# Layer norms in two halves: normalise, transpose and modulate by token pairs through two PSUM banks, with two unread products behind them in place of four

## The chip, the cores and the metric

One Trainium2 chip, one of its cores. The metric is the device time of one execution of the whole program in microseconds (us), the median of the runs. VectorE (DVE), ScalarE (ACT), TensorE (PE), GpSimd (POOL) and SyncE (SP) each run their own instruction stream in order and wait for one another by semaphores.

## What is computed

Two transformer layers over 8 sequences of 512 tokens with 128 features, float32. In each layer a layer norm, scaled and shifted by a row of modulation (one per sequence), stands ahead of the token mixer and ahead of the feed-forward part:

```
for layer in (0, 1):
    sa, ca, ga, sb, cb, gb = modulation(c)            # per sequence
    h = layernorm(x) * (1 + ca) + sa
    x = x + ga * mixer(h)      # layer 0: causal attention, 16 heads of 8; layer 1: gated delta net, 12 heads
    h = layernorm(x) * (1 + cb) + sb
    x = x + gb * ffn(h)        # layer 0: top 2 of 8 experts; layer 1: dense, 512 wide
```

## The kernel before

A loop over the 8 sequences (`Fori(0, NB)`) runs in every engine's stream; the order of the work within an iteration is written out by hand, in lists of stages (`pe_stages`, `act_stages`, `dve_stages`, `pool_stages`) for the delta net and in plain order elsewhere. The 512 tokens are NT = 4 tiles of 128 (tokens on partitions, features along the row). Semaphores count up over the whole run: `at(b, signal, k)` is the k-th count of iteration b, with the counts of one iteration in `IN_ROW`.

There are four norms in an iteration, numbered k. **k = 1** stands ahead of the experts, **k = 2** ahead of the delta net, **k = 4** (`LEAVE`, the leaving norm) ahead of the dense feed-forward part, and **k = 3** (`ENTER[1]`, the entry norm) is the first norm of the next sequence, which is worked on ahead of time, in the last chunk of the delta net. k = 0 is the same entry norm for the first sequence, ahead of the loop.

Each goes the same way through four engines. `statistics` (VectorE) makes means and variances of all four tiles; `deviation` (ScalarE, lines 1551 to 1555) makes the reciprocal deviation `rstd`. `normalise` (VectorE, line 1142) writes `xn` in four instructions of 128x128 and then raises `ln_xn` once. `transpose_norm` (TensorE, lines 511 to 515) waits for that, transposes the four tiles into one PSUM bank, `ln_bank` (bank 0), and raises `ln_ps` once. `modulate` (VectorE, line 1147) waits for that, reads the whole bank in one 128x512 instruction, scales and shifts it into `h_t` (for the entry norms into `h_0`), and raises `h_ready`. The products that read the result wait for `h_ready`: the router (line 680) at k = 1, the gate inputs (line 725) at k = 2, the second router (line 1053) at the leaving norm.

Around three of the norms TensorE's `layer_norm` (lines 575 to 580) issues products that nobody reads, `keep_warm(bank, n)` (line 509, 128x512 in bfloat16): 22, 24 or 2 ahead of the transposes, and 4 between the transposes and the wait for `h_ready`.

The entry norm in the loop has none of these. TensorE's list there reads: the last chunk's `levels`, `enter_norm` (the four transposes), `gate_first` and `gate` (the gate products, line 943, which read `h_t` of the current sequence), `enter_qkv` (lines 520 to 528, the first readers of `h_0`), then `key_part` and `query_part` (the state products, line 952) and the rest of the chunk. VectorE's list reads `enter_stats`, `rms`, `enter_norm`, `enter_h` (modulate), `scale`, `enter_qkv`. After `enter_qkv` ScalarE copies out queries and keys (`qkf`), POOL splits them into parts (lines 1856 to 1864), and SyncE's queue takes them to memory and back as stacks (lines 1991 and 2000); the first two scores of the next sequence, issued just ahead of the leaving norm (lines 1048 and 1049), wait for these stacks. At the leaving norm VectorE's next work behind modulate are row maxima of these scores (line 1171) and the routing (from line 1489).

Of the kernel before, what the change touches and what calls it, by code (L numbers as in the profile page):

```python
# [8 lines left out]
ALU = mybir.AluOpType  # L9
# [3 lines left out]
P = 128  # L13
MASKED = -1.0e30
ENTER, LEAVE = (0, 3), 4
# [4 lines left out]
    "x_in": 16, "b2_gated": 1, "bp_gated": 1, "x_biased": 1, "w_in": 32, "wc_in": 64, "gates_in": 16, "v_pads": 1, "xin_free": 1, "x_done": 1, "out_sent": 16,  # L20
    "ln_var": 4, "ln_rstd": 4, "ln_xn": 4, "ln_ps": 4, "h_ready": 4, "dve_step": 215, "act_step": 21, "pool_step": 0,
    "qk_ps": 2, "qk_f": 2, "qk_parts": 6, "rest_made": 4, "v_ps": 1, "v_ready": 1, "parts_out_q": 144, "parts_out_k": 144, "stacks_in_low": 32, "stacks_in_high": 32, "s_ps": 22,
# [15 lines left out]
def at(b, signal, k, ahead=0):  # L38

    return b * IN_ROW[signal.name] + ahead * IN_ROW[signal.name] + k  # L40
# [7 lines left out]
def adaln_two_layers(nc, L0_attn_x, L0_attn_w_qkv, L0_attn_b_qkv, L0_attn_w_proj, L0_attn_b_proj, L0_ffn_W1, L0_ffn_b1,  # L48
# [4 lines left out]
    NB, T, D = L0_attn_x.shape  # L53
# [28 lines left out]
    with ExitStack() as ctx:  # L82
# [223 lines left out]

        ln_bank = PS[0]
        qk_banks, v_bank = PS[0:2], PS[2]
# [185 lines left out]
        def _(pe):  # L494
# [16 lines left out]
            def transpose_norm(b, k):  # L511
                pe.wait_ge(ln_xn, at(b, ln_xn, k + 1))
                for t in range(NT):
                    last = tr(ln_bank[:, t * P:(t + 1) * P], xn[:, t, :], ident[:, :])
                last.then_inc(ln_ps, 1)

# [3 lines left out]
            def enter_qkv(b, ahead):  # L520
                pe.wait_ge(h_ready, at(b, h_ready, ENTER[ahead] + 1))
                if ahead:
                    pe.wait_ge(gate_ready, at(b, gate_ready, NG * (NT - 1)))
                for i in range(2):
                    mm(qk_banks[i][:, :], wqkv[:, i * D:(i + 1) * D], h_0, start=True, stop=True).then_inc(qk_ps, 1)
                for t in range(NT):
                    last = mm(v_bank[:, t * D:(t + 1) * D], h_0[:, t * P:(t + 1) * P], wqkv[:, 2 * D:3 * D], start=True, stop=True)
                last.then_inc(v_ps, 1)
# [43 lines left out]
            with pe.Fori(0, NB) as b:  # L572
                lowers = [0]

                def layer_norm(k):
                    bank, n = {1: (7, 22), 2: (5, 24), LEAVE: (7, 2)}[k]
                    keep_warm(bank, n)
                    transpose_norm(b, k)
                    keep_warm(bank, 4)
                    pe.wait_ge(h_ready, at(b, h_ready, k + 1))  # L580

# [376 lines left out]
                def key_part(c):  # L958

                    pe.wait_ge(s_ready, at(b, s_ready, 2 * c + 1))  # L960
                    if c + 1 == NT:
                        pe.wait_ge(h_ready, at(b, h_ready, ENTER[1] + 1))
                    pe.wait_ge(lv_sb, at(b, lv_sb, L_SB * (c + 1)))
# [111 lines left out]
        def _(dve):  # L1075
# [63 lines left out]
            def normalise(b, k, src):  # L1139
                dve.wait_ge(ln_rstd, at(b, ln_rstd, k + 1))  # L1140
                for t in range(NT):
                    last = V.tensor_scalar(xn[:, t, :], src[:, t, :], mv[:, 0, t:t + 1], rstd[:, t:t + 1], ALU.subtract, ALU.mult)
                last.then_inc(ln_xn, 1)

            def modulate(b, k, dst, mod):
                dve.wait_ge(ln_ps, at(b, ln_ps, k + 1))
                V.tensor_scalar(dst, ln_bank[:, :], mod[:, 1:2], mod[:, 0:1], ALU.mult, ALU.add).then_inc(h_ready, 1)

# [660 lines left out]
        def _(pool):  # L1809
# [82 lines left out]
            with pool.Fori(0, NB) as b:  # L1892
# [3 lines left out]
                pool.wait_ge(bp_gated, at(b, bp_gated, 1))  # L1896
                pool.wait_ge(ln_xn, at(b, ln_xn, 1))
                G.tensor_tensor(xin[:, :, :], xin[:, :, :], gated[:, 0, :].unsqueeze(1).to_broadcast([P, NT, D]), ALU.add).then_inc(x_biased, 1)
# [191 lines left out]
```

## Time and profile before

| | |
|---|---|
| median of 3 runs | 2789.67 us (2787.68 to 2790.66) |
| the profiled execution's own time | 2795.61 us |
| its span, first to last instruction | 2793.9 us |
| mean granted clock of TensorE | 0.961 |
| busy: TensorE / VectorE / ScalarE / POOL | 87% / 64% / 52% / 30% |

In timeline rows the columns are start and length in us from the span's start, engine, line of the kernel, operation, what is written from what, the shape and the count; in brackets stands the engine's idle time ahead of the row and what ended it. PEld is TensorE's loading of weights, which overlaps its products. A product of float32 operands shows as two records, a transpose as one. The ends of TensorE's records are modelled.

### The profile page before, as it was taken

The numbers are of one execution on the slowest core, as the hardware profiler recorded it, in microseconds if no ns is written. First come the engines' busy times: TensorE is split into PE (matmuls) and PEld (weight loads), VectorE is DVE, ScalarE is ACT, GpSimd is POOL, SyncE is SP. The second block draws the span as 40 slices with busy tenths as digits, with TensorE's granted clock in tenths as the row PEclk, the third lists the DMA queues.
The fourth block names the chain that finished last, engine by engine and source line by source line (L and its number), as shares of the span: only waits on it lengthen the run. The fifth ranks groups of instructions, "written<-read, shape, count | busy, mean of one in ns | idle before, by whom it ended". The sixth has DMA issues, their size and how long they took to land.

```text
span 2793.9 us, 65708 instructions
## 1 busy us (share of the span) xinstructions
PE 2440.6 (87%) x24090; PEld 1704.2 (61%) x24299; DVE 1793.1 (64%) x4697; ACT 1453.6 (52%) x3129; POOL 824.7 (30%) x581
## 2 busy tenths in 40 slices
PE   3898989899898988989889898898988989889997
PEld 2456755477554875547755577555774567655675
DVE  3467764777737766378664786557765678646776
ACT  0465534755448543385434754447544574446643
POOL 3045210552106511065100552015420253204521
PEclk8999999999999989999899998999999999999999
DMA  8201131010310103101130011300132011220113
GB/s 276 81 3 20 16 100 73 4 22 13 104 69 10 19 14 115 55 12 19 22 128 32 13 19 44 132 5 16 16 101 78 1 19 19 95 78 2 20 16 99
DMA packets 226986, 138.32 MB, mean 50 GB/s; under 512 B 173567, under 2 KB 209799, under 8 KB 219431
## 3 DMA queue, kind: packets, MB, share of 16 engines
q1 hardware_dynamic: 221670, 126.26, 16.1%
q10 hardware_dynamic: 4980, 7.60, 0.7%
q8 instruction: 207, 3.39, 0.5%
q14 instruction: 129, 1.06, 0.1%
HBM read 95.10 MB, written 38.71 MB: 48 GB/s over the span
## 4 chain that ended last, share of the span: by engine, by line
PE 50%; DVE 18%; ACT 15%; issue 9%; DMA 4%; SPq 3%; POOL 1%; DVEq 0%; ACTq 0%; POOLq 0%
PE bank L914 7%; PE bank L699 4%; PE bank L509 3%; PE bank L952 3%; PE bank L1013 3%; PE bank L690 3%; DVE small L1367 3%; PE bank L622 3%; ACT arena L1638 2%; ACT arena L1637 2%; PE bank L1033 2%; ACT vq L1645 2%; DVE blk_tx L1369 2%; DVE mx L1171 2%; PE bank L547 2%
## 5 line engine op out<-in xcount | busy, mean ns | idle before, releaser
L1912 POOL TENSOR_TENSOR arena<-upto,gk 128x1536 f32<-128x1536 f32 x32 | 88.1, 2752 | 679.2 <-DVE beta L1308 679.2
L1315 DVE SCALAR_TENSOR_TENSOR arena<-bank,conv,arena 128x510 f32<-128x510 f32 x320 | 237.1, 747 | 44.8 <-ACT arena L1638 27.2
L1171 DVE TENSOR_REDUCE mx<-bank 128x2 f32<-128x768 f32 (+3 forms) x187 | 202.1, 1123 | 56.6 <-PE bank L548 55.1
L509 PE MATMUL bank<-mask_k,ident_bf 128*128 128x512 bf16 x848 | 221.7, 389 | 17.4 <-issue 15.8
L1904 POOL TENSOR_TENSOR arena<-arena 128x511 f32<-128x511 f32 x160 | 201.6, 1270 | 56.8 <-DVE arena L1315 56.8
L1601 ACT ACTIVATE arena<-bank 128x384 f32<-128x384 f32 (+1 forms) x384 | 168.5, 547 | 49.1 <-PE bank L607 49.0
L760 PE MATMUL bank<-h_pad,arena 128*128 128x512 f32 x320 | 165.6, 615 | 28.5 <-DVE arena L1315 21.7
L547 PE MATMUL bank<-vq 128*128 128x128 bf16 (+3 forms) x528 | 122.0, 315 | 56.0 <-issue 35.7
L1367 DVE TENSOR_TENSOR small<-blk_tx,blk 96x1 f32<-96x1 f32 (+14 forms) x480 | 142.7, 297 | 16.5
L1622 ACT ACTIVATE arena<-bank,b1e 128x512 f32<-128x512 f32 x128 | 87.8, 686 | 116.8 <-PE bank L690 111.7
L1276 DVE SCALAR_TENSOR_TENSOR arena<-bank,comb,arena 128x128 f32<-128x128 f32 x256 | 72.1, 344 | 114.8 <-PE bank L699 113.7
L509 PEld LDWEIGHTS bank<-mask_k,ident_bf 128*128 128x128 bf16 x976 | 89.4, 100 | 92.3 <-issue 16.3
L1966 POOL TENSOR_TENSOR arena<-arena 128x1536 f32<-128x1536 f32 x24 | 65.9, 2747 | 243.3 <-DVE arena L1419 243.3
L699 PEld LDWEIGHTS bank<-arena 128*128 128x128 f32 x1024 | 122.5, 192 | 23.1 <-issue 23.0
L1763 ACT ACTIVATE arena<-bank,dec 128x128 f32<-128x128 f32 x384 | 102.2, 398 | 50.2 <-PE bank L952 50.2
L1369 DVE TENSOR_REDUCE blk_tx<-small 96x1 f32<-96x1 f32 (+14 forms) x480 | 113.0, 235 | 16.5
L1736 ACT COPY u<-bank 32x192 f32<-32x192 f32 x128 | 39.7, 310 | 161.0 <-PE bank L914 159.4
L699 PE MATMUL bank<-arena 128*128 128x128 f32 x1024 | 123.4, 275 | 0.0
L837 PE MATMUL bank<-vq 64*128 64x128 f32 x1536 | 108.6, 284 | 16.2 <-DVE bm L1349 9.1
L837 PEld LDWEIGHTS bank<-vq 64*128 64x128 f32 x1536 | 96.4, 187 | 42.6 <-DVE bm L1349 17.5
L952 PE MATMUL bank<-state,vq 64*128 64x128 f32 x1536 | 117.1, 307 | 4.6 <-ACT arena L1746 4.6
L690 PE MATMUL bank<-h_pad,arena 128*128 128x512 f32 x256 | 120.6, 598 | 0.0
(300 smaller groups left out, 5949.0 us busy)
## 6 DMA issues: line engine op xcount, KB each, us to landing
vq<-q_rows SPq DMA_DIRECT2D x18, 1024.0 KB, 8.5
vq<-k_rows SPq DMA_DIRECT2D x18, 1024.0 KB, 11.4
arena<-w_bounce SPq DMA_DIRECT2D x16, 1024.0 KB, 6.0
q_rows<-qkp SPq DMA_DIRECT2D x81, 128.0 KB, 2.4
k_rows<-qkp SPq DMA_DIRECT2D x81, 128.0 KB, 2.4
arena<-wv_rows SPq DMA_DIRECT2D x8, 768.0 KB, 10.2
ogt<-wv_rows SPq DMA_DIRECT2D x8, 768.0 KB, 11.8
t_bounce<-blk_tx SPq DMA_DIRECT2D x32, 192.0 KB, 2.1
```

The source lines that it names most:

```text
L509: mm(PS[bank][:, :], ident_bf[:, :], mask_k[:, :, :].rearrange("p h w -> p (h w)"), start=True, stop=True)
L547: mm(ps[:, j, :], q_stack[:, h, t * P:e], k_stack[:, h, 0:e], start=(j == 0), stop=False)
L690: mm(ps[:, :], w1t[:, n, :], h_t[:, :], start=True, stop=True).then_inc(hid_ps, 1)
L699: last = mm(ps[:, t * D:(t + 1) * D], hid[:, e % 2, j, t * P:(t + 1) * P], w2t[:, e * HT + j, :], start=(j == 0), stop=(j == HT - 1))
L837: last = mm(banks[g][:, j * P:(j + 1) * P], qk_t[rows, NP + h // 2, sl], qk_t[rows, with_first + h // 2, sl], start=True, stop=True)
L914: last = mm(out_at, lhs, rhs, start=True, stop=True)
L952: last = mm(banks[g][:, j * P:(j + 1) * P], qk_t[rows, first + h // 2, sl], state[rows, h // 2, :], start=True, stop=True)
L1171: V.reduce_max(dst, unit_scores(u), AX.X).then_inc(s_max, 1)
L1315: ins = V.scalar_tensor_tensor(a[:, k:T], ps[:, 0:T - k], conv[:, n, 3 - k:4 - k], a[:, k:T], ALU.mult, ALU.add)
L1367: V.tensor_tensor(tmp, cols[:, 0:i, 0:i], a[:, i, 0:i].unsqueeze(1).to_broadcast([NBK * HD, i, i]), ALU.mult).then_inc(dve_step, 1)
L1369: V.tensor_reduce(blk_t[:, i * BS:i * BS + i], tmp, AX.X, ALU.add, negate=True).then_inc(dve_step, 1)
L1904: G.tensor_tensor(acc[:, n % 4, 1:T], acc[:, n % 4, 1:T], second(n)[:, 0:T - 1], ALU.add).then_inc(taps_added, 1)
```

## The change

Normalise raises `ln_xn` twice, behind the second and the fourth tile. TensorE waits twice and transposes two tiles behind each wait, the first two into bank 0, the others into bank 6 (bank 2 for the entry norms), raising `ln_ps` behind each pair. Modulate becomes two instructions of 128x256, one for each pair and bank, each with its own wait and its own `h_ready`. Readers of the result wait for the second. The counts of an iteration double in `IN_ROW`, and the waits on them (also POOL's ahead of adding the bias, line 1897, and TensorE's in `key_part`, line 962) are renumbered. Behind the transposes `keep_warm` issues 2 products, not 4.

```diff
@@ -18,7 +18,7 @@
 
-    "ln_var": 4, "ln_rstd": 4, "ln_xn": 4, "ln_ps": 4, "h_ready": 4, "dve_step": 215, "act_step": 21, "pool_step": 0,
+    "ln_var": 4, "ln_rstd": 4, "ln_xn": 8, "ln_ps": 8, "h_ready": 8, "dve_step": 215, "act_step": 21, "pool_step": 0,
@@ -304,7 +304,9 @@
             "rt_ps", "rt_d", "rt_e", "rt_ready", "f_ps", "f_sb", "f2_ps")]
 
 
-        ln_bank = PS[0]
+        def ln_banks(k):
+            return PS[0], PS[2] if k in ENTER else PS[6]
+
         qk_banks, v_bank = PS[0:2], PS[2]
         y2_bank, proj_bank = PS[4], PS[5]
         max_banks, y_bank, yt_bank = [PS[0], PS[7]], PS[5], PS[7]
@@ -509,16 +511,18 @@
                     mm(PS[bank][:, :], ident_bf[:, :], mask_k[:, :, :].rearrange("p h w -> p (h w)"), start=True, stop=True)
 
             def transpose_norm(b, k):
-                pe.wait_ge(ln_xn, at(b, ln_xn, k + 1))
                 for t in range(NT):
-                    last = tr(ln_bank[:, t * P:(t + 1) * P], xn[:, t, :], ident[:, :])
-                last.then_inc(ln_ps, 1)
+                    if t % 2 == 0:
+                        pe.wait_ge(ln_xn, at(b, ln_xn, 2 * k + t // 2 + 1))
+                    last = tr(ln_banks(k)[t // 2][:, t * P:(t + 1) * P], xn[:, t, :], ident[:, :])
+                    if t % 2:
+                        last.then_inc(ln_ps, 1)
 
             def enter_norm(b, ahead):
                 transpose_norm(b, ENTER[ahead])
 
             def enter_qkv(b, ahead):
-                pe.wait_ge(h_ready, at(b, h_ready, ENTER[ahead] + 1))
+                pe.wait_ge(h_ready, at(b, h_ready, 2 * ENTER[ahead] + 2))
                 if ahead:
                     pe.wait_ge(gate_ready, at(b, gate_ready, NG * (NT - 1)))
                 for i in range(2):
@@ -576,8 +580,8 @@
                     bank, n = {1: (7, 22), 2: (5, 24), LEAVE: (7, 2)}[k]
                     keep_warm(bank, n)
                     transpose_norm(b, k)
-                    keep_warm(bank, 4)
-                    pe.wait_ge(h_ready, at(b, h_ready, k + 1))
+                    keep_warm(bank, 2)
+                    pe.wait_ge(h_ready, at(b, h_ready, 2 * k + 2))
 
                 def lower():
 
@@ -959,7 +963,7 @@
 
                     pe.wait_ge(s_ready, at(b, s_ready, 2 * c + 1))
                     if c + 1 == NT:
-                        pe.wait_ge(h_ready, at(b, h_ready, ENTER[1] + 1))
+                        pe.wait_ge(h_ready, at(b, h_ready, 2 * ENTER[1] + 2))
                     pe.wait_ge(lv_sb, at(b, lv_sb, L_SB * (c + 1)))
                     if c == 0:
                         pe.wait_ge(v_tok, at(b, v_tok, NTOK))
@@ -1140,11 +1144,14 @@
                 dve.wait_ge(ln_rstd, at(b, ln_rstd, k + 1))
                 for t in range(NT):
                     last = V.tensor_scalar(xn[:, t, :], src[:, t, :], mv[:, 0, t:t + 1], rstd[:, t:t + 1], ALU.subtract, ALU.mult)
-                last.then_inc(ln_xn, 1)
+                    if t % 2:
+                        last.then_inc(ln_xn, 1)
 
             def modulate(b, k, dst, mod):
-                dve.wait_ge(ln_ps, at(b, ln_ps, k + 1))
-                V.tensor_scalar(dst, ln_bank[:, :], mod[:, 1:2], mod[:, 0:1], ALU.mult, ALU.add).then_inc(h_ready, 1)
+                for i in range(2):
+                    half = slice(T // 2 * i, T // 2 * (i + 1))
+                    dve.wait_ge(ln_ps, at(b, ln_ps, 2 * k + i + 1))
+                    V.tensor_scalar(dst[:, half], ln_banks(k)[i][:, half], mod[:, 1:2], mod[:, 0:1], ALU.mult, ALU.add).then_inc(h_ready, 1)
 
             def enter_stats(b, ahead):
                 dve.wait_ge(x_in, at(b, x_in, 16, ahead))
@@ -1894,7 +1901,7 @@
                 G.tensor_tensor(gated[:, 1, :], b2f[:, :], gates[:, 3, :], ALU.mult).then_inc(b2_gated, 1)
                 G.tensor_tensor(gated[:, 0, :], bproj[:, :], gates[:, 0, :], ALU.mult).then_inc(bp_gated, 1)
                 pool.wait_ge(bp_gated, at(b, bp_gated, 1))
-                pool.wait_ge(ln_xn, at(b, ln_xn, 1))
+                pool.wait_ge(ln_xn, at(b, ln_xn, 2))
                 G.tensor_tensor(xin[:, :, :], xin[:, :, :], gated[:, 0, :].unsqueeze(1).to_broadcast([P, NT, D]), ALU.add).then_inc(x_biased, 1)
 
                 def convolve(i):
```

## Rows read from the trace of the kernel before

**Rows 1.** The page, part 1: each engine's busy time (share of the span) and instructions.
```profile
PE 2440.6 (87%) x24090; PEld 1704.2 (61%) x24299; DVE 1793.1 (64%) x4697; ACT 1453.6 (52%) x3129; POOL 824.7 (30%) x581
```

**Rows 2.** The page, part 4: the chain that ended last, by engine.
```profile
PE 50%; DVE 18%; ACT 15%; issue 9%; DMA 4%; SPq 3%; POOL 1%; DVEq 0%; ACTq 0%; POOLq 0%
```

**Rows 3.** The chain in order of time (start, us, what), second iteration, entry and leaving norm.
```profile
695.31 1.13 DVE xn L1142 x4
696.48 1.11 PE bank L514 x4
697.60 3.45 PE bank L943 x6
...
727.57 1.13 DVE xn L1142 x4
728.74 0.67 PE bank L514 x4
...
730.17 1.29 DVE mx L1171 x2
```

**Rows 4.** Timeline of the second norm (k = 2), first iteration.
```profile
164.30 1.11 DVE L1142 TENSOR_SCALAR xn<-xs,mv,rstd 128x128 f32<-128x128 f32 x4 [0.60 <-ACT rstd L1555]
165.47 0.66 PE L514 MATMUL bank<-ident,xn 128*128 128x128 f32 x4 [0.93 <-DVE xn L1142]
...
165.97 1.03 PE L509 MATMUL bank<-mask_k,ident_bf 128*128 128x512 bf16 x4
166.17 0.81 DVE L1147 TENSOR_SCALAR h_pad<-bank,mod_b 128x512 f32<-128x512 f32 x1 [0.75 <-PE bank L514]
167.03 0.97 PEld L725 LDWEIGHTS bank<-wgb,h_pad 128*128 128x128 f32 x8 [0.54 <-DVE h_pad L1147]
```

**Rows 5.** Timelines of short windows: two transposes (k = 2), two normalises and two transposes (entry).
```profile
165.47 0.44 PE L514 MATMUL bank<-ident,xn 128*128 128x128 f32 x2 [0.93 <-DVE xn L1142]
...
695.83 0.59 DVE L1142 TENSOR_SCALAR xn<-xin,mv,rstd 128x128 f32<-128x128 f32 x2
696.48 0.69 PE L514 MATMUL bank<-ident,xn 128*128 128x128 f32 x2 [2.15 <-DVE xn L1142]
```

**Rows 6.** VectorE line 1413, by shape (busy, mean ns), then one pair in the timeline.
```profile
L1413 DVE TENSOR_TENSOR state<-bank,arena 128x512 f32<-128x512 f32 x24 | 16.6, 692 | 16.3 <-issue 8.3 <-PE bank L1002 7.8
L1413 DVE TENSOR_TENSOR state<-bank,arena 128x256 f32<-128x256 f32 x24 | 10.0, 415 | 0.0
...
1007.74 1.02 DVE L1413 TENSOR_TENSOR state<-bank,arena 128x512 f32<-128x512 f32 x2 [1.44 <-issue]
```

**Rows 7.** Timeline of the first norm (k = 1): second iteration, one row; then third iteration.
```profile
465.05 0.66 PE L514 MATMUL bank<-ident,xn 128*128 128x128 f32 x4 [0.37 <-DVE xn L1142]
...
796.65 1.12 DVE L1142 TENSOR_SCALAR xn<-xs,mv,rstd 128x128 f32<-128x128 f32 x4 [0.60 <-ACT rstd L1555]
798.17 0.57 PEld L514 LDWEIGHTS bank<-ident,xn 128*128 128x128 f32 x4
798.39 0.60 PE L514 MATMUL bank<-ident,xn 128*128 128x128 f32 x4
...
799.89 0.41 PEld L680 LDWEIGHTS bank<-router,h_pad 128*128 128x128 f32 x3 [0.54 <-DVE h_pad L1147]
```

**Rows 8.** Timeline, third iteration: normalise of the entry; then scores, normalise, transposes of the leaving norm.
```profile
1034.28 1.11 DVE L1142 TENSOR_SCALAR xn<-xin,mv,rstd 128x128 f32<-128x128 f32 x4 [5.72 <-ACT rstd L1555]
...
1067.15 0.23 PEld L547 LDWEIGHTS bank<-vq 128*128 128x128 bf16 x4 [1.37 <-DMA vq<-k_rows]
...
1067.71 1.12 DVE L1142 TENSOR_SCALAR xn<-xs,mv,rstd 128x128 f32<-128x128 f32 x4 [0.60 <-ACT rstd L1555]
...
1068.92 0.58 PEld L514 LDWEIGHTS bank<-ident,xn 128*128 128x128 f32 x4
```

**Rows 9.** Busy time by window (PE, PEld, DVE, ACT, POOL; then granted clock): entry, k = 2.
```profile
696.48:699.10 2.62, 2.62 (x7) 1.59 (x8) 1.43 (x5) 0.54 (x1) 0.00 (x0) 0.50 0.00 0
...
164.54:165.47 0.93, 0.00 (x1) 0.00 (x0) 0.88 (x4) 0.00 (x0) 0.00 (x0) 1.00 0.00 0
```


## The prediction, made before the changed kernel was run

> **What bounds the kernel now.** I read four views in turn. The page's first part says how full each engine is: TensorE is busy for 87% of the span, VectorE for 64%, ScalarE for 52% [rows 1]. That alone doesn't say that TensorE is the bound, so the chain that ended last comes next: TensorE holds half of it, VectorE 18%, ScalarE 15% [rows 2]. The chain in order of time then shows what a layer norm is to it. In the second iteration the next token block's norm (the entry norm) and the leaving norm both stand on the chain as normalise on VectorE, then four transposes on TensorE, and then, at the entry, the gate products, at the leaving norm VectorE's next work [rows 3]. Third, the timeline of one norm, first iteration, second norm [rows 4]: the reader should see a relay with one runner at a time. All times below count from the start of normalise (164.30). Normalise runs to 1.11, the transposes from 1.17 to 1.83, modulate from 1.87 to 2.68, and the first product that reads the result begins at 2.73. TensorE fills the holes with unread products, which end at 2.70 and so don't hold the reader up. The runs shown have a median of 2789.67 us; the profiled execution took 2795.61, 5.94 more. I make the sum against the latter and carry the same difference to the median. Less than about 0.2% (5.6 us) can't be told from no change here.
>
> **Normalise, transpose, modulate in halves.** There are 24 norms of this kind in the loop (three in each of eight iterations) and eight entry norms, plus one entry norm ahead of the loop.
>
> Now the same relay in halves. Two normalises end 0.59 after the first began [rows 5], so the first signal leaves at 0.59 in place of 1.11. The signal takes 0.06 to reach TensorE (165.41 to 165.47, [rows 4]), so the first pair of transposes can begin at 0.65. Two transposes take 0.44 [rows 5], so they end at 1.09, and VectorE hears of it 0.04 later (166.13 to 166.17, [rows 4]), at 1.13. VectorE is in normalise until 1.11 anyway, so the first half of modulate costs no waiting. The second pair begins at 1.17, as the first transpose does now, ends at 1.61 and is heard of at 1.65.
>
> The trace of before has no modulate of 256 elements. Its bounds: not under half of the whole one (0.40) and not over the whole one (0.81) [rows 4]. The nearest rows are one VectorE line that reads PSUM in both widths: 0.692 at 512 elements, 0.415 at 256 [rows 6]. So 256 elements fewer save 0.277, and I take 0.81 - 0.28 = 0.53. The two run one behind the other in 1.02, less than their sum of 1.107, though each has a wait of its own [rows 6]: an overlap of 0.09. So the first half runs 1.13 to 1.66, the second may begin at 1.57, must wait for 1.65, and ends at 2.18. The reader begins 0.05 later, at 2.23 in place of 2.73: **0.50 us for each norm that TensorE doesn't hold up.** With the ends of the half's price this is between 0.62 (0.40 each) and -0.02 to -0.07 (0.81 each: 1.13 to 1.94, then to 2.66 or 2.75).
>
> Against splitting, the Trainium skill has a rule in "VectorE: DVE Perf Modes", section "The TRN2 errata": each instruction pays a fixed latency, so tile to 512 elements or more. The rows of both widths agree that halves cost more than a half (0.53 against 0.40). By the rule alone, both halves put behind all four transposes, the reader would come at 1.87 + 0.53 + 0.53 - 0.09 + 0.05 = 2.89, later than now; but the first half lies beside the second pair of transposes, and the sum keeps 2.23.
>
> **Where TensorE is free.** The early start is worth something only if TensorE has come through its earlier queue. At the second norm (k = 2) its unread products end 0.24 after normalise began, in all eight iterations, and TensorE then sits idle for 0.93 [rows 4]. At the first norm it idles 0.37 in five iterations [rows 7], so it was there at 0.80 at the latest; if not before, the reader would come at 2.30 and 0.43 be saved. A busy TensorE's ends are modelled, and a late norm loads its transposes' weights 0.22 ahead of the first one (798.17 and 798.39, [rows 7]), so I count these five as free. In the other three the 22 unread products drain late: in the third iteration the transposes' weights load at 1.52 and the reader comes at 3.24 [rows 7]. There the pairs run back to back, the first ends 0.22 before the fourth transpose does now (798.99, or 2.34), and the two halves end at 3.13, so the reader comes at 3.18: 0.06 saved. At the leaving norm, three iterations (first, third, seventh) come too late for the early pair, because the scores ahead of it waited for a stack that a DMA brings (1.37 idle in the third, whose transposes' weights load at 1.21, [rows 8]); by the same working 0.05 to 0.2 saved. That makes 8 + 5 + 5 = 18 free norms and six late ones: 18 x 0.50 + 0.5 = 9.5 us. After the norm nothing else is late: at k = 1 and 2 the products go on in TensorE's own order, and at the leaving norm VectorE, whose row maxima and routing stand next on the chain [rows 3], is released 0.5 earlier too.
>
> **The entry norm.** Its result isn't waited for: the gate products stand between. What gates them is TensorE's order: idle for 2.15 until normalise ends, then four transposes, then the gate products [rows 3, 5]. Two of the four now lie ahead. At the clock granted there (0.50, the 1.2 GHz level, [rows 9]) four take 1.11 and two 0.69 [rows 3, 5], so the gate products start 0.42 earlier; at the full clock it would be 0.66 - 0.44 = 0.22. I take 0.42: eight times, 3.4 us. The gate products, the next block's projections and the state products follow on TensorE without a gap, so it stays on the path. VectorE's extra instruction lies in its wait. The norm ahead of the loop I cost at nothing: the work that hides it is the loading of constants and the stacks, which SyncE's queue issues one after another; without that cover it would give 0.5 once.
>
> **The rest.** Two unread products fewer behind the transposes, 48 in all: with four, TensorE's queue would end 0.86 after the second pair, about 2.5, past 2.23; with two it ends at about 2.05, so the cut is what keeps the early reader from waiting and costs nothing else. The second bank only lets TensorE write one half while VectorE reads the other. One more wait on TensorE stands between the pairs; behind it are only the second pair and the unread products. One more on VectorE has only the second half behind it. POOL's wait asks for the same moment as before, under a doubled count. No DMA is moved.
>
> **Sum:** 9.5 + 3.4 = 12.9 us. The profiled execution would go from 2795.61 to 2782.7, the median from 2789.67 to **2776.8**.
>
> **The rivals.**
> - The entry's clock recovers sooner (0.11). TensorE's pause there shrinks from 2.15 to 1.64, and a pause of 0.93 at the second norm leaves the clock at 1.00 [rows 5, 9]. From entry to leaving norm the second iteration took 32.26 and the third 33.43, from normalise to normalise [rows 3, 8], a difference of 1.17. Half of that in eight iterations is 4.7: 2772.1. Against it: the clock was low before that pause in most iterations.
> - The early pair finds TensorE busy at all first and leaving norms (0.07). Then 16 norms give 0.06 and eight 0.50: 1.0 + 4.0 + 3.4 = 8.4, so 2781.3.
> - A half costs what the whole does (0.11). Eighteen norms then give -0.07 to 0.02, and only the entry is left: 2786 to 2788, no change that can be told. The rows of both widths speak against it. The rule on small tiles in the Trainium skill's "VectorE: DVE Perf Modes" points this way.
> - Slower: the clock falls at the norms (0.04), since 48 unread products are gone. The price is at most 1.17 a norm (the two iterations above). It decides when 16 of the 24 norms are hit ((12.9 + 5.6) / 1.17); at all 24, 28.1 - 12.9 = 15.2 later: 2805. Against it: the pauses at the second norm become 0.41, 0.08 and 0.18 where one of 0.93 did no harm [rows 4, 9]. The Trainium skill's "TensorE: Matmul & The Clock Gate", section "What's actually happening", says activity releases the throttle; by it fewer products speak for this rival, shorter pauses against.
>
> **How the numbers follow.** The forecast has 0.67. Its own spread: 0.44 to 0.55 a free norm, 0.22 to 0.42 at each entry, gives 2775 to 2780, and the clock's luck at the entries some 4 either way. The range 2770 to 2785 takes in the first two rivals and leaves out the third, the slower one and some tail: 2 in 10. Faster by over 0.2%: 0.67 + 0.11 + 0.07 = 0.85; within 0.2%: 0.11; slower: 0.04.
>
> **What would show it.** At the second norm of any iteration: first transpose 0.65 after normalise began, modulate in two of about 0.53, the reader at 2.23. At the entry: transposes in two pairs, the gate products' weights 0.4 sooner after normalise. Wrong would be: halves near 0.8, a second half that starts long after 1.65, a reader held by unread products, more low-clock stretches behind the norms, or the time saved waiting again for a stack's DMA ahead of the leaving norm.

## The result, and the profile after

The changed kernel took 2770.51 us in the median (20 runs, 2754.82 to 2788.14), the kernel before 2788.45 in its 20 runs beside them (2772.52 to 2802.34): a ratio of 0.9933 (95% interval 0.9914 to 0.9952). It is faster by 17.9 us where 12.9 had been forecast, a ratio of 0.9954, just outside the interval. The profiled execution took 2771.53 us at a mean granted clock of 0.967; the one of before had 0.961.

The page of the changed kernel, part 1 (engines) and the first line of part 4 (the chain that ended last):

```profile
PE 2444.4 (88%) x24251; PEld 1691.8 (61%) x24251; DVE 1799.6 (65%) x4730; ACT 1454.9 (53%) x3129; POOL 825.3 (30%) x581
...
PE 50%; DVE 16%; ACT 14%; issue 8%; DMA 6%; SPq 4%; POOL 2%; DVEq 0%; ACTq 0%; POOLq 0%
```

PEld counts 24251 where [rows 1] had 24299: the 48 unread products that are gone (24 norms, two each). On the chain VectorE and ScalarE fell (18% and 15% in [rows 2]), DMA and SyncE's queue rose (from 4% and 3%): work that had been beside the chain now stands on it.

**The relay.** Timeline of the changed kernel, the second norm of the first iteration, which answers to [rows 4]:

```profile
164.95 1.11 DVE L1146 TENSOR_SCALAR xn<-xs,mv,rstd 128x128 f32<-128x128 f32 x4 [0.60 <-ACT rstd L1562]
165.60 0.20 PEld L517 LDWEIGHTS bank<-ident,xn 128*128 128x128 f32 x2 [0.90 <-DVE xn L1146]
...
166.09 1.05 DVE L1154 TENSOR_SCALAR h_pad<-bank,mod_b 128x256 f32<-128x256 f32 x2
166.12 0.20 PEld L517 LDWEIGHTS bank<-ident,xn 128*128 128x128 f32 x2 [0.31 <-DVE xn L1146]
...
166.39 0.59 PE L511 MATMUL bank<-mask_k,ident_bf 128*128 128x512 bf16 x2
167.19 0.97 PEld L729 LDWEIGHTS bank<-wgb,h_pad 128*128 128x128 f32 x8 [0.70 <-DVE h_pad L1154]
```

Counted from normalise, as in the forecast: first pair at 0.65, second at 1.17, modulate from 1.14 to 2.19 in two, the reader at 2.24. It is so in all eight iterations. All instructions of the modulate line (count, then shortest, median and longest in ns, from its first start to its last):

```profile
L1154 DVE TENSOR_SCALAR h_pad<-bank,mod_b x48: 533/544/545, 127.3 to 2746.5; 128x256 f32<-128x256 f32 x48
```

A half takes 0.54 us, where 0.53 had been taken from another line's two widths [rows 6].

**The entry norm**, third iteration, which answers to [rows 3] and [rows 8]:

```profile
1026.98 1.12 DVE L1146 TENSOR_SCALAR xn<-xin,mv,rstd 128x128 f32<-128x128 f32 x4 [3.44 <-ACT rstd L1562]
...
1027.64 1.20 PE L517 MATMUL bank<-ident,xn 128*128 128x128 f32 x4 [1.64 <-DVE xn L1146]
1028.15 0.29 PEld L517 LDWEIGHTS bank<-ident,xn 128*128 128x128 f32 x2 [0.23 <-DVE xn L1146]
...
1028.42 0.55 PEld L947 LDWEIGHTS bank<-wgate,h_pad 128*128 128x128 f32 x2
```

The first gate weights load 1.44 behind normalise (1.34 in the four iterations at the full clock). In the kernel before, same iteration (normalise at 1034.28, [rows 8]), it was 1.86:

```profile
1036.14 0.55 PEld L943 LDWEIGHTS bank<-wgate,h_pad 128*128 128x128 f32 x2
```

That is 0.42 sooner, as forecast. TensorE's pause is 1.64 instead of 2.15.

**The leaving norm**, third iteration, timeline; the iteration of [rows 8]:

```profile
1058.95 1.11 DVE L1146 TENSOR_SCALAR xn<-xs,mv,rstd 128x128 f32<-128x128 f32 x4 [0.60 <-ACT rstd L1562]
1058.99 0.23 PEld L551 LDWEIGHTS bank<-vq 128*128 128x128 bf16 x4 [1.79 <-DMA vq<-k_rows]
...
1060.76 0.57 PEld L517 LDWEIGHTS bank<-ident,xn 128*128 128x128 f32 x4
...
1062.44 0.97 PEld L1057 LDWEIGHTS bank<-router,h_pad 128*128 128x128 f32 x8 [0.93 <-DVE h_pad L1154]
```

Here the early pair isn't early. Normalise began 32.0 us behind the entry's (33.4 before), the stack's DMA did not come earlier by as much, so the scores start 0.04 after normalise and the transposes at 1.81; the reader comes at 3.49. In this execution all eight leaving norms are late (readers at 2.97 to 4.16; before, six of eight at 2.73, the others at 2.81 and 2.92). Of the first norms six of eight are late (readers at 3.07 to 3.33), because the unread products ahead of them drain late, after a stretch at low clock; second iteration,

```profile
459.17 1.61 PEld L511 LDWEIGHTS bank<-mask_k,ident_bf 128*128 128x128 bf16 x8
459.25 1.12 DVE L1146 TENSOR_SCALAR xn<-xs,mv,rstd 128x128 f32<-128x128 f32 x4 [0.60 <-ACT rstd L1562]
460.89 0.57 PEld L517 LDWEIGHTS bank<-ident,xn 128*128 128x128 f32 x4
```

So 10 of the 24 norms were free, not 18, and yet the gain was larger than forecast. The experiments look for the reason of both.

The chain of waits in order of time shows what the leaving norm now hangs on (third iteration, changed kernel; start, us, what):

```profile
1041.37 1.04 POOL qkp L1863
1042.42 0.06 SPq L1998
...
1048.34 0.60 SPq L1998
1048.93 0.04 issue
1048.98 2.43 DMA k_rows<-qkp
1051.43 7.52 DMA vq<-k_rows
1058.95 0.05 issue
1058.99 0.40 PE bank L551 x4
```

POOL's last part, SyncE's issues one after another, the parts to memory, the stack back from it, the scores.

**Time and clock.** Every run lists its mean granted clock. One kernel's runs spread by some 0.5% either way, and the time goes with the clock: fitted within the kernels, all together, it falls by 2.36 us for each 0.001 more (1.7 to 2.9 in single kernels). Two numbers are therefore given for each kernel below: its ratio in medians, and what remains against the kernel before on the same chip when every run is moved along that line to one clock (0.966). The second is an estimate, good to about 1 us, and it takes for granted that one line holds for every kernel.

### The profile page after: what moved, and what is told of

It is laid out like the page before. It is cut to its first block, busy times and chain, and to the rows that moved or that the text cites. A ratio compares the mean times of both kernels' runs of the same rounds, so it can differ in the third digit from the quotient of the medians.

```text
span 2769.8 us, 65894 instructions
## 1 busy us (share of the span) xinstructions
PE 2444.4 (88%) x24251; PEld 1691.8 (61%) x24251; DVE 1799.6 (65%) x4730; ACT 1454.9 (53%) x3129; POOL 825.3 (30%) x581
## 4 chain that ended last, share of the span: by engine, by line
PE 50%; DVE 16%; ACT 14%; issue 8%; DMA 6%; SPq 4%; POOL 2%; DVEq 0%; ACTq 0%; POOLq 0%
PE bank L918 7%; PE bank L703 4%; PE bank L511 4%; PE bank L694 3%; PE bank L626 3%; PE bank L956 3%; PE bank L1017 3%; DVE small L1374 3%; ACT arena L1645 2%; ACT arena L1644 2%; PE bank L551 2%; ACT vq L1652 2%; DMA vq<-k_rows 2%; DVE mx L1178 2%; PE bank L606 2%
## 5 line engine op out<-in xcount | busy, mean ns | idle before, releaser
L511 PE MATMUL bank<-mask_k,ident_bf 128*128 128x512 bf16 x928 | 240.3, 391 | 0.0
L551 PE MATMUL bank<-vq 128*128 128x512 bf16 (+3 forms) x544 | 122.8, 312 | 58.4 <-issue 32.0
L606 PE MATMUL bank<-vq 128*128 128x512 bf16 (+3 forms) x512 | 109.0, 305 | 19.5 <-DMA vq<-m_bounce 12.4
```

Source lines behind the costliest of these rows:

```text
L511: mm(PS[bank][:, :], ident_bf[:, :], mask_k[:, :, :].rearrange("p h w -> p (h w)"), start=True, stop=True)
L551: mm(ps[:, j, :], q_stack[:, h, t * P:e], k_stack[:, h, 0:e], start=(j == 0), stop=False)
```

## The experiments

Each ran in five rounds beside the kernel before. The first four shared a chip, the next four another, the last four a third.

**Four products kept.** Halves as in the change, the old number of unread products.

```diff
-                    keep_warm(bank, 2)
+                    keep_warm(bank, 4)
```

> The changed kernel with four unread products behind the transposes again in place of two. Relay theory: the queue of four ends about 2.5 us after normalise began, past the 2.24 at which the second half is ready, so each second norm's reader comes 0.2 to 0.3 us later and so do the first norms whose transposes are early; 8 to 13 norms, 2 to 4 us slower than the changed kernel, ratio to the kernel before 0.994 to 0.996. Rival (the unread products hold the clock up): the mean granted clock rises over the changed kernel's and the time falls below it, ratio under 0.992.

2774.37 us, 0.9966 (0.9947 to 0.9985); at one clock 11.1 faster. The second norm (normalise at 162.58), timeline:

```profile
163.92 0.64 PEld L511 LDWEIGHTS bank<-mask_k,ident_bf 128*128 128x128 bf16 x4
164.02 1.03 PE L511 MATMUL bank<-mask_k,ident_bf 128*128 128x512 bf16 x4
164.82 0.97 PEld L729 LDWEIGHTS bank<-wgb,h_pad 128*128 128x128 f32 x8 [0.27 <-DVE h_pad L1154]
```

The reader's weights load 2.24 behind normalise, as with two products; its first product starts at 2.31 in place of 2.24, and the products behind the reader begin at 3.16 with four as with two. So the expected 0.2 to 0.3 a norm did not come. The cut was not what keeps the early reader from waiting, yet the kernel with the cut has the better ratio.

**The three later norms alone**, the entry norms left whole (and two products).

```diff
+SPLIT = (1, 2, LEAVE)
...
+                if k not in SPLIT:
+                    pe.wait_ge(ln_xn, at(b, ln_xn, 2 * k + 2))
+                    for t in range(NT):
+                        last = tr(PS[0][:, t * P:(t + 1) * P], xn[:, t, :], ident[:, :])
+                    last.then_inc(ln_ps, 2)
+                    return
```

Normalise and modulate have the same branch.

> The changed kernel with the entry norms whole, as before; the first, second and leaving norms in halves. Relay theory: eight second norms at 0.50 and two to five first norms, nothing at the leaving norm, since its transposes now wait for the scores in every iteration: 5 to 7 us under the kernel before, ratio 0.9975 to 0.998. Rival (the halves at the three norms also bring the clock): as fast as the changed kernel, ratio about 0.993. The prediction's own sum would give 9.5 us, 0.9966.

2769.57 us, 0.9958 (0.9939 to 0.9977); at one clock 6.3 faster, as the relay theory had it, and the rest comes with a clock 2.9 thousandths above the kernel before's. In its profile 13 norms are free (all second, five first, no leaving norm).

**The entry norms alone** (and four products): the same edit with `SPLIT = (0, 3)` and `keep_warm(bank, 4)`.

> Only the entry norms in halves, the other three whole with four unread products. Relay theory: the gate products start 0.42 earlier, 3.4 us in all, ratio 0.9988. Rival (the shorter pause at the entry keeps the clock up, which is where the rest of the gain is): 8 to 14 us, ratio 0.995 to 0.997, with a higher mean granted clock than the kernel before.

2784.84 us, 1.0004 (0.9988 to 1.002); at one clock 2.2 faster. But this kernel's whole norms are not quite those of before: in them each engine counts up by two at once (`then_inc(ln_ps, 2)`), and behind TensorE's transposes that costs time. The second norm, timeline (normalise at 165.12):

```profile
166.29 0.66 PE L518 MATMUL bank<-ident,xn 128*128 128x128 f32 x4 [0.93 <-DVE xn L1153]
...
167.06 0.81 DVE L1162 TENSOR_SCALAR h_pad<-bank,mod_b 128x512 f32<-128x512 f32 x1 [0.82 <-PE bank L518]
```

From the end of the transposes to modulate it takes 0.11, where [rows 4] have 0.04, and the reader comes at 2.80 in place of 2.73. It is 0.11 at all 24 whole norms of this kernel and at all nine whole entry norms of the kernel with the three later norms alone, and 0.04 at all 33 norms of the kernel before, which counts by one. The estimate of what this run loses so, and the change does not, is 14 times 0.07 (the first and second norms with a reader at 2.80) to 24 times, or 1.0 to 1.7 us. With them the entry gives 3.2 to 3.9. The two parts make 6.3 + 2.2 = 8.5 as measured, 9.5 to 10.2 with this put right; both together, with four products, had 11.1. With an error of about 1 on each, that is no difference.

**Scores behind the second router**, so that the leaving norm waits for no stack (with 7 unread products ahead of it).

```diff
-                scores(b, 1, 0)
-                scores(b, 1, 1)
                 layer_norm(LEAVE)
...
                 last.then_inc(rt_ps, 1)
+                scores(b, 1, 0)
+                scores(b, 1, 1)
```

> The changed kernel with the first two scores of the next sequence moved behind the second router, and seven unread products ahead of the leaving norm's transposes in place of two. If the stacks' transfers have become what the leaving norm waits for, its reader comes at 2.24 after normalise in place of 3.0 to 4.2 and part of that (0.3 to 1.2 us an iteration, since VectorE's row maxima now wait for the scores) is kept: 3 to 9 us under the changed kernel, ratio 0.990 to 0.992. Rival (the scores are on the path in any order): the same as the changed kernel, 0.993, or slower where row maxima hold up the routing.

2781.05 us, 0.9992 (0.9972 to 1.0012); at one clock 0.9 slower than before. A leaving norm of this kernel (fourth iteration), timeline:

```profile
1394.87 1.12 DVE L1146 TENSOR_SCALAR xn<-xs,mv,rstd 128x128 f32<-128x128 f32 x4 [0.60 <-ACT rstd L1562]
...
1397.12 0.97 PEld L1055 LDWEIGHTS bank<-router,h_pad 128*128 128x128 f32 x8 [0.70 <-DVE h_pad L1154]
...
1398.04 0.38 PE L551 MATMUL bank<-vq 128*128 128x128 bf16 x4
...
1399.11 1.23 DVE L1178 TENSOR_REDUCE mx<-bank 128x8 f32<-128x1024 f32 x1 [2.05 <-PE bank L552]
```

All eight leaving norms are free now (reader at 2.24 or 2.25), and nothing is won, where 3 to 9 us had been expected: the scores come 3.2 behind normalise, the row maxima wait 2.05 for them, and from leaving normalise to the next first norm an iteration takes 72.9 us in the mean of seven, 70.1 in the changed kernel. Part of this difference is time at the low clock; iterations with the same small time at it take 71.3 to 71.8 here (four) and 69.0 to 70.8 in the two profiles of the changed kernel (seven). VectorE's row maxima are what this stage hangs on; the router is not.

**The kernel before with two products**: the cut alone.

```diff
-                    keep_warm(bank, 4)
+                    keep_warm(bank, 2)
```

> The kernel before, with two unread products behind the transposes in place of four, nothing else. The prediction's theory: with whole norms the four end at 2.70 and the reader comes at 2.73, so nothing changes, ratio 1.000. Code theory (fewer instructions move the place at which TensorE's next 16 KB of instructions are fetched, from about 13 to about 17 us after the entry's normalise, onto the last issues of SyncE's stack parts): the slow issue stands at 16 to 18 us, the first stack load is issued 2.6 to 3.2 after POOL's last part in place of 2.2, and the leaving norm is held up by its scores in most iterations. Clock theory (two products raise the mean granted clock, as 0.968 against 0.965 in the kernels so far): ratio 0.997 to 0.998 with a clock of 0.968.

2765.3 us, 0.9957 (0.9931 to 0.9983): as fast as many of the split kernels, with no norm in halves, and faster than the 0.997 to 0.998 expected of the clock. Its norms gain nothing (reader at 2.73, as in [rows 4]), and at one clock it is 0.4 faster, that is, no different. By this line all of it is clock: 5.1 thousandths more than the kernel before on that chip, in the mean of twelve runs. In its profile four of the eight leaving norms are late (readers at 2.82 to 3.90), with whole norms. Its profiled execution:

```profile
core 0: 2755.6 us, clock 0.975
```

**Four products at the leaving norm only**, and the reverse, **four at the first two norms only.**

```diff
+                    keep_warm(bank, 4 if k == LEAVE else 2)
```

> The changed kernel with four unread products at the leaving norm alone, two at the first and second. These instructions stand behind the entry in TensorE's program, so by the code theory the fetch stays late (16 to 18 us after the entry's normalise) and the leaving norm stays held up, as in the changed kernel. If it is the late leaving norm that goes with the higher clock, the clock is 0.968 and the ratio 0.993 to 0.995; if it is the products at the leaving norm, the clock is 0.964 to 0.965 and the ratio 0.997.

> The changed kernel with four unread products at the first and second norm, two at the leaving norm. By the code theory the fetch goes back to 12 to 14 us after the entry's normalise, the stack load is issued 2.2 after POOL's last part, and the leaving norm is free in several iterations; at equal clock 1 to 2 us under the changed kernel. If the higher clock goes with the late leaving norm, the clock is 0.964 to 0.965 and the ratio 0.996 to 0.997; if with the products at the leaving norm, 0.968 and 0.992 to 0.993.

(In the second, 2 and 4 change places.) Four at the leaving norm: 2763.57 us, 0.9952 (0.993 to 0.9974), clock 1.8 thousandths above before. Four at the first two: 2770.19 us, 0.9971 (0.9953 to 0.999), clock 2.0 below. At one clock they are 10.9 and 11.5 faster, no difference. So what the cut brings to the clock comes from the first two norms, whose products stand ahead of the entry norm in TensorE's stream. The leaving norms' readers come at 2.24 to 4.25 in the first (mean 3.31), at 2.24 to 3.10 in the second (2.70); one is free in each, where several had been expected in the second.

**The query stack's load first.** SyncE issues the first half of the query stack ahead of the last third of the key parts, to bring the scores forward.

```diff
+                        if (i, n) == (1, 2):
...
+                            sp.dma_start(q_stack[:, 0:8, :], stack_rows[0][:, 0:8, :]).then_inc(stacks_in[0], 16)
                         sp.wait_ge(qk_parts, at(b, qk_parts, PARTS * i + n + 1, ahead))
```

> The changed kernel with the load of the query stack's first half issued ahead of the last third of the key parts, so that the key stack's first half has less ahead of it. If the stacks hold up the leaving norm, its scores begin 1 to 3 us earlier against the entry's normalise, the leaving norm's reader comes at 2.24 to 2.6 after normalise in most iterations, and at equal clock the kernel gains 4 to 8 us, ratio 0.990 to 0.992. Rival (the transfers share the bandwidth, so the order changes nothing, or the wait for the query parts holds up the key parts): no gain, 0.993, or slower.

2773.21 us, 0.9971 (0.9947 to 0.9994); at one clock 0.7 faster, so most of the halves' gain is gone, against an expected 4 to 8 more. The scores did not come forward but fell back, to 0.2 to 1.3 behind the leaving normalise in all iterations, and the readers to 3.68 to 4.78; from leaving normalise to the next first norm iterations with the same small time at the low clock as above take 70.9 in the mean of four, 69.8 in the changed kernel's seven. The load waits for its rows to reach memory, and the last key parts wait behind it in SyncE's queue. A later stack costs the whole kernel: that is the chain shown above, from its other side.

**Two full products and two short ones** behind the transposes of the first two norms: as many instructions as with four, less work.

```diff
                     keep_warm(bank, 2)
+                    for _ in range(0 if k == LEAVE else 2):
+                        mm(PS[bank][:, 0:P], ident_bf[:, :], mask_k[:, 0, :], start=True, stop=True)
```

> The changed kernel with two short unread products (128 columns, about 0.06 us each) added behind the two long ones at the first and second norm: as many instructions ahead of the entry as with four, nearly the time of two. If the place of the instruction fetch decides the clock and the leaving norm, this behaves like four products: the slow SyncE issue at 12 to 14 us after the entry's normalise, a clock 1 to 2 thousandths under the kernel before on the same chip, ratio about 0.997. If the long products themselves decide it, it behaves like the changed kernel: a clock 2 to 4 thousandths above, ratio 0.993.

2770.4 us, 0.9965 (0.9945 to 0.9984), clock 0.4 thousandths below before; at one clock 11.1 faster. It behaves like four products.

**Four behind, two fewer ahead**: at the first two norms as many instructions and as much work up to the reader as in the changed kernel, the products put elsewhere (the leaving norm has two more).

```diff
-                    bank, n = {1: (7, 22), 2: (5, 24), LEAVE: (7, 2)}[k]
+                    bank, n = {1: (7, 20), 2: (5, 22), LEAVE: (7, 2)}[k]
...
-                    keep_warm(bank, 2)
+                    keep_warm(bank, 4)
```

> The changed kernel with four unread products behind the transposes at all three norms and two fewer ahead of them at the first and second: as many instructions ahead of the entry as the changed kernel. If the place of the fetch decides, the slow issue stands at 14 to 18 us and the clock 2 to 4 thousandths above the kernel before's, ratio 0.993 to 0.995; if the four long products behind the transposes do, a clock at or under the kernel before's and a ratio of 0.997.

2765.94 us, 0.9953 (0.9933 to 0.9974), clock 1.6 above; at one clock 9.6 faster. The clock lies nearer to the changed kernel's than to that of the kernels with four.

**Eighteen products ahead of the first norm**, not 22, so that the early pair finds TensorE free, beside **the changed kernel once more**.

```diff
-                    bank, n = {1: (7, 22), 2: (5, 24), LEAVE: (7, 2)}[k]
+                    bank, n = {1: (7, 18), 2: (5, 24), LEAVE: (7, 2)}[k]
```

> The changed kernel with 18 unread products ahead of the first norm's transposes in place of 22. The relay theory: in iterations where the clock is low there, the queue drains 0.9 to 1.7 us sooner, so the first norm's reader comes nearer to 2.24; five or six iterations, 3 to 5 us at equal clock. Rival: the pause that opens costs the clock what the queue gives, or the clock stays low into the experts: no gain at all.

> The changed kernel once more, on the chip of the three runs beside it: ratio 0.9933 within its interval (0.991 to 0.995), and by the kernels with two products so far a mean granted clock 2 to 5 thousandths above the kernel before's.

Eighteen: 2762.77 us, 0.9941 (0.9921 to 0.9961), clock 3.2 above, at one clock 12.1 faster. The changed kernel: 2761.79 us, 0.9939 (0.9917 to 0.9961), clock 2.7 above, at one clock 10.0 faster. With 18 all eight first norms are free (readers at 2.24 or 2.25; four of eight in the second profile of the changed kernel), and the one execution profiled was the fastest seen (2745.20 us), but the ratios can't be told apart, and at one clock the 2.1 us between them are within the errors of both. It is no clear improvement, nor is any other version here.

## Why the prediction was right or wrong

**Direction and mechanism: right.** The first pair at 0.65, halves of 0.54, the second one from 1.65, the reader at 2.24: at the second norm each step came as worked out. The rival in which a half costs the whole falls by the modulate row (544 ns against 809). The rule on small tiles that the prediction names (the Trainium skill's "VectorE: DVE Perf Modes", section "The TRN2 errata") is written for operations that read SBUF, and modulate reads PSUM. Its direction shows here as well, since two halves of 544 ns cost more than one whole of 809; the first half lies beside the second pair of transposes, and so the reader comes sooner all the same.

**Entry norms: right.** Forecast 3.4; the entry alone gave 2.2 at one clock, 3.2 to 3.9 with what its edit cost the other norms. The gate weights came 0.42 sooner at the low clock, as worked out. The rival of an early recovering clock shows in the traces but not in the time: the gate products found the full clock in none of eight iterations before, in four of the changed kernel's and in two of the entry's own run, and in those two the leaving normalise came 30.5 behind the entry's, where none of before's came sooner than 32.26. Yet the entry's own run has a mean clock 0.2 thousandths below before's.

**The other norms: 9.5 forecast, 6.3 measured.** The term that was mis-sized is the count of free norms, and in it the five leaving norms: 18 were counted from one execution of before, and 10 were found in the changed kernel's. The first norms come and go with the clock ahead of them, from execution to execution (two free, then four); over the nine split kernels with 22 products ahead 44 of 72 are free, five in eight, as forecast. Of the leaving norms 3 of 56 are, in the seven of these kernels that have scores and stack loads where they were. Without the five the forecast's own sum is 13 x 0.50 + 0.2 = 6.7. The forecast's sentence "After the norm nothing else is late" doesn't hold there, and the last sentence of what would show it wrong, the time waiting again for a stack's DMA ahead of the leaving norm, is what happened.

The halves and the cut both have a part in it. The way from entry to leaving normalise became shorter (mean of eight 32.17, before 32.81), that of the stacks by less: POOL's last part ends 0.45 sooner behind the entry's normalise (mean 20.36, before 20.81), but the first stack load is issued no sooner (23.09, before 23.02); in the second profile they are 0.75 and 0.38 sooner. With four products kept the halves alone make the leaving norms late by less (readers at 2.25 to 3.05, mean 2.67; in the changed kernel's two profiles 3.42 and 3.13), and the cut alone, where the way did not become shorter (33.0), makes four of eight late. Freeing the leaving norm alone doesn't bring the time back: with the scores moved away all eight were free, and the time was lost at the row maxima.

At one clock the whole change gives 10.0 by the last run of it, against 12.9 forecast; 6.7 + 3.4 = 10.1 is the forecast without the five leaving norms.

**The two products: the step that failed.** "The cut is what keeps the early reader from waiting and costs nothing else": both halves of that sentence were wrong. With four products the reader came at 2.24 too. And the cut by itself, in the kernel of before, gave 0.9957, by the line through the clock alone. In its second measurement the changed kernel is 2779.9 - 2763.6 = 16.3 us faster in the means of the runs (19.7 in medians; 17.9 in the first measurement), at a clock 2.7 thousandths higher. By the line 2.7 x 2.36 = 6.4 of that is clock, and the rest, some 10, is what stands at one clock. Measured another way, the halves with four products are 8.0 us faster in the means (on another chip), so that some 8 are left for the cut. So the relay gave a little less than forecast, and a term that had been set at nothing gave some 6 to 8 us. That the time came out near the forecast, at the fast end of its range (2770.51 in 2770 to 2785), is luck: one term was too large and another, left out, made up for it and more.

The slower rival looked at the right thing, the clock, and had the wrong sign. It took fewer unread products for a lower clock, on the strength of the Trainium skill's "TensorE: Matmul & The Clock Gate", section "What's actually happening": activity releases the throttle. The run with the cut alone has 48 products less and a clock 5.1 thousandths higher, so here the measurement speaks against that use of the rule.

**What sets the clock, as far as the runs go.** Mean clock against the kernel before on the same chip, in thousandths (mean of 7 or 12 runs, error about 1), by the number of TensorE instructions at the first two norms:

| instructions there | kernels | clock |
|---|---|---|
| as before | four kept; entry alone; four at the first two; two and two short | -1.3, -0.2, -2.0, -0.4 |
| fewer | cut alone; three norms alone; scores behind; four at leaving; query stack first; four behind, fewer ahead; eighteen; changed again | +5.1, +2.9, +1.9, +1.8, +2.5, +1.6, +3.2, +2.7 |

No kernel of one group lies among the other, though single neighbours (-0.2 and +1.6) are parted by little more than their errors. Two short products count like two long ones, and four behind with two fewer ahead like the change. So, as far as one run of each can tell, it goes with the number of instructions and not with TensorE's work in them or their place at the norm. Where the clock falls: in the busy time by stretch (columns: us; PE, PEld, DVE, ACT, POOL; granted clock, share of the DMA engines, GB/s) some 10 and 27 us behind the third leaving normalise, before,

```profile
1078.20:1081.40 3.20, 3.20 (x11) 1.47 (x10) 1.49 (x3) 0.69 (x1) 0.00 (x0) 0.50 0.00 0
1095.40:1098.50 3.10, 3.10 (x12) 1.44 (x11) 1.88 (x2) 1.74 (x2) 0.75 (x2) 0.50 0.35 73
```

and in the changed kernel, behind its third leaving normalise:

```profile
1069.50:1072.70 3.20, 3.17 (x21) 2.09 (x22) 2.87 (x4) 0.69 (x1) 0.00 (x0) 1.00 0.00 0
1086.60:1089.80 3.20, 3.08 (x29) 2.13 (x26) 2.62 (x3) 2.88 (x7) 1.85 (x3) 1.00 0.09 33
```

At 0.50 (1.2 GHz) the first stretch holds 11 products, at 1.00 (2.4 GHz) 21. In the profiled executions of the kernels with as many instructions as before (its own among them, with 5 of 8) this dip at about 10 is in 23 of 40 iterations, in those of the others in 13 of 72, and in the changed kernel's two in none of 16.

Why the count of instructions decides that is open. The two pauses of TensorE ahead of the dip, at 6.2 to 8.8 and 8.2 to 10.8 behind the leaving normalise, are in all kernels. What the count does move, and the trace shows it, is the place of an instruction fetch (last section); that the fetch is what shifts the clock was not shown, and one profile speaks against it: the execution with 18 products has the highest clock of the 14 profiled (0.978), and its fetch is early in each of the second to sixth iterations (13.0 to 14.7). Nor is it the late leaving norm by itself, the other explanation that the expectations name: with the scores behind the router no leaving norm is late, and the clock is 1.9 above.

## What to carry to other kernels

Cutting a chain of engines in halves is worth what a timeline of one instance says, but count how many instances are free of their neighbours only after asking what the shortened way now arrives ahead of, here a stack that POOL, SyncE's queue and two transfers bring one after another. An edit of filler instructions need not be free: give the clock a term of its own, up to some 12 us in this kernel (5.1 x 2.36), of either sign, and measure the filler alone before giving its effect to the restructuring. When an experiment takes a part of a change back, read from the trace that the part is as it was: a count raised by two at once made each whole norm 0.07 later here, and a gain of 3 us looked like 2. Where the time follows the granted clock from run to run, compare at one clock as well as in medians.

## What the hardware showed that was not expected

**A slow issue of SyncE's queue stands at each instruction fetch.** The page of the changed kernel lists a queue of instruction loads (packets, MB, share of 16 engines):

```profile
q8 instruction: 207, 3.39, 0.5%
```

That is 16 KB each. In the second to sixth iteration of every kernel here one of the 18 issues of stack parts takes 0.7 to 2.0 us where the others take 0.52 to 0.62 (with the query stack first, most iterations have a second one). The chain of waits of the kernel before, third iteration:

```profile
1047.41 0.52 SPq L1991
1047.93 0.04 issue
1047.97 1.58 SPq L1991
1049.56 0.04 issue
1049.60 0.60 SPq L1991
```

and of the kernel with the three later norms alone, same iteration:

```profile
1041.74 0.61 SPq L2011
1042.35 0.05 issue
1042.47 1.38 SPq L2011
1043.85 0.04 issue
1043.89 0.60 SPq L2011
```

In the second one's stretch, 1042.3 to 1044.0, the transfer view has one such fetch, and in the trace it begins at 16.94 behind the entry normalise, within 0.03 us of the long issue:

```profile
q8 instruction: 1, 0.02, 3.5%
```

In all 112 iterations of the 14 profiles the longest of the 18 issues begins between 0.2 ahead of such a fetch and 0.6 behind it; that the fetch is what lengthens the issue is read from this alone. The first long issue is 13.7 us behind the entry normalise, the second 16.9. The place goes with the number of instructions: in the second to sixth iteration of the kernels with as many as before (25 iterations) it lies between 11.0 and 14.4, in those with fewer it lies between 11.6 and 17.8, past 15 in 24 of 45. Early, POOL's next part isn't there yet and the lost time is taken up; late, nothing takes it up, and in the changed kernel's profile the first stack load is issued 2.9 behind POOL's last part (second iteration) and in the kernel with four products 2.1. That is part of why the changed kernel's leaving norms wait. Whether it costs time is not shown: at one clock the split kernels with as many instructions as before are 11.1 to 11.5 faster, the changed kernel 10.0, but the other split kernels with fewer 9.6, 10.9 and 12.1.

**One kernel, many clocks.** The changed kernel's 20 runs have mean clocks from 0.961 to 0.975 and times from 2788.14 to 2754.82, in which the forecast's whole gain would fit. Five rounds resolve 0.2% only because many runs are taken together.
